# A ViT block on one core: inputs laid out on the host in the order the engines read them, in place of turns on chip

### What does this kernel compute?

```python
def reference(x, ...):
    # tokens
    patches = _patchify(x, 16)                        # (32, 36, 768)
    tokens = jnp.einsum('bnd,ed->bne', patches, W) + b
    h = jnp.concatenate([cls, tokens], axis=1) + pos_embedding      # (32, 37, 256)
    # attention
    paths = jax.nn.sigmoid(h @ Wp + bp)               # 8 heads x 5 levels
    agree = pq * pk + (1.0 - pq) * (1.0 - pk)
    sim = jnp.cumprod(agree, axis=-1).sum(axis=-1) / DEPTH          # causal mask
    attn = jax.nn.softmax(sim, axis=-1)
    h = _layernorm(h + (attn @ (h @ Wv)) @ Wo)
    # feed-forward
    y = silu(layernorm_affine(h) @ dequant(fc1_q, fc1_scales) + fc1_bias)
    z = y @ dequant(fc2_q, fc2_scales) + fc2_bias
    return _layernorm(h + h + 0.5 * z)
```

### What was edited?

The host now hands over the patches as (chunk, channel, 128 pixels, 2, 288 patches), the token weights as (channel, 128, 2, 256), all small vectors and the positions as one table of columns, and the other weights with their rows split over partitions. All turns and reorderings of x and of the token weights on chip are gone. Chunk 0 is projected channel by channel, chunks 1 to 3 whole; the token weights are loaded by ScalarE's queue, the patches by SyncE's. The bias loads stand behind the weights on ScalarE's queue. The dequantising of the feed-forward weights moves one round of the loop later (its second half becomes two pieces in round 3). The diff, cut:

```diff
-    KEEP_BUSY = {"before the first half": 14, "before the second half": 4}
+    KEEP_BUSY = 12
...
-        x_rows = sb("x_rows", [HR, 2 * C, PATCH * IMG])
-        x_pat = sb("x_pat", [HR, 2, GRID, PATCH * PATCH])
-        xT = sb("xT", [128, KT, 2, GRID, HR])
-        w_rows = sb("w_rows", [128, E2, PATCH_DIM])
-        wT = sb("wT", [128, KT, D])
-        pos_rows = sb("pos_rows", [T, D])
+        xT = sb("xT", [128, CHUNKS, C, KC, CP])
+        wT = sb("wT", [128, C, KC, D])
         N_VEC = 4 * E2 + FB
-        vec_rows = sb("vec_rows", [N_VEC, 128])
-        vec_cols = sb("vec_cols", [128, N_VEC])
-        tokb_col, cls_col, gamma_col, beta_col = (vec_cols[:, i * E2:(i + 1) * E2] for i in range(4))
-        b1_col = vec_cols[:, 4 * E2:N_VEC]
+        columns_sb = sb("columns_sb", [128, N_VEC + E2 * T])
+        tokb_col, cls_col, gamma_col, beta_col = (columns_sb[:, i * E2:(i + 1) * E2] for i in range(4))
+        b1_col = columns_sb[:, 4 * E2:N_VEC]
+        pos_col = columns_sb[:, N_VEC:].rearrange("p (e t) -> p e t", e=E2)
...
-        def first_half_bank(chunk, e):
-            return ((bank_p, bank_o), (bank_z, bank_w))[chunk][e]
+        def token_bank(chunk, e):
+            return ((bank_p, bank_o), (bank_z, bank_w), (bank_z, bank_z), (bank_z, bank_z))[chunk][e]
...
-            def x_block(n):
-                half, c = divmod(n, C)
-                src = x[half * HALF:(half + 1) * HALF, c].rearrange("b (g i) w -> b g (i w)", i=PATCH)
...
+            def patch_block(chunk, c):
+                sp.dma_start(xT[:, chunk, c], patches_in[chunk, c]).then_inc(x_in[chunk][c], 16)
+
+            for ih in range(KC):
+                sp.dma_start(xT[:, 0, 0, ih], patches_in[0, 0, :, ih]).then_inc(x0_in[ih], 16)
+            patch_block(0, 1)
+            patch_block(0, 2)
             for c in range(C):
-                x_block(C + c)
-            sp.dma_start(wo[:], Wo.rearrange("(e p) n -> p e n", p=128)).then_inc(wo_in, 16)
-            sp.dma_start(q1[:], fc1_q.rearrange("(g p) n -> p g n", p=128)).then_inc(q1_in, 16)
+                patch_block(1, c)
+            sp.dma_start(wvp[:], wvp_in_rows).then_inc(wvp_in, 16)
+            for chunk in (2, 3):
+                for c in range(C):
+                    patch_block(chunk, c)
+            sp.dma_start(wo[:], wo_in_rows).then_inc(wo_in, 16)
+            sp.dma_start(q1[:], fc1_q).then_inc(q1_in, 16)
             sp.dma_start(s1[:].rearrange("p g n -> p (g n)"),
                          fc1_scales.rearrange("(o g) n -> o (g n)", o=1).broadcast_to([128, G1 * F])).then_inc(s1_in, 16)
-            sp.dma_start(q2[:], fc2_q.rearrange("(g p) n -> p g n", p=128)).then_inc(q2_in, 16)
+            sp.dma_start(q2[:], fc2_q).then_inc(q2_in, 16)
             sp.dma_start(s2[:].rearrange("p g n -> p (g n)"),
                          fc2_scales.rearrange("(o g) n -> o (g n)", o=1).broadcast_to([128, G2 * D])).then_inc(s2_in, 16)
...
-            def keep_busy(when):
-                for i in range(KEEP_BUSY[when]):
+            def keep_busy():
+                for i in range(KEEP_BUSY):
                     pe.transpose(bank_z[:, (i % 4) * 128:(i % 4 + 1) * 128], ident[:], ident[:])
 
-            def turn_weight(c):
+            def turn_weights_of_subsets():
+                pe.wait_ge(weight_set, 5)
+                pe.transpose(bank_w[:, 0:1], weight_row[:].rearrange("o i a b -> o (i a b)"),
+                             ident[0:1, 0:1]).then_inc(weight_psum, 1)
+
+            def first_products():
+                for ih in range(KC):
+                    pe.wait_ge(w0_in[ih], 16)
+                    pe.wait_ge(x0_in[ih], 16)
+                    for e in range(E2):
+                        mm(token_bank(0, e)[:, 0:CP], wT[:, 0, ih, e * 128:(e + 1) * 128], xT[:, 0, 0, ih],
+                           start=(ih == 0), stop=False)
+
+            def more_products(c):
                 pe.wait_ge(w_in[c], 16)
-                if c > 0:
-                    pe.wait_ge(xT_act, c)
-                for i in range(2):
...
+                pe.wait_ge(x_in[0][c], 16)
                 for e in range(E2):
-                    pe.transpose(vec_bank[:, e * T:(e + 1) * T], pos_rows[:, e * 128:(e + 1) * 128], ident[0:T, 0:T])
-                at = E2 * T
-                pe.transpose(vec_bank[:, at:at + N_VEC], vec_rows[:], ident[0:N_VEC, 0:N_VEC])
...
+                    for ih in range(KC):
+                        last = mm(token_bank(0, e)[:, 0:CP], wT[:, c, ih, e * 128:(e + 1) * 128], xT[:, 0, c, ih],
+                                  start=False, stop=(c == C - 1 and ih == KC - 1))
+                    if c == C - 1:
                         last.then_inc(tok_psum, 1)
 
-            def first_products():
-                pe.wait_ge(wT_ready, 1)
-                for k in range(2):
...
+            def project(chunk, e, at=range(KT), turn=None, turn_at=KT):
+                for k in at:
+                    c, ih = divmod(k, KC)
                     if k == turn_at:
                         turn_normed(turn)
-                    if e == 0 and c == 2 and k >= KT - 2:
-                        pe.wait_ge(xT_act if k % 2 else xT_dve, 2 * C)
-                    last = mm(bank_z[:, 0:CP], wT[:, k, e * 128:(e + 1) * 128], patches(k, c), start=(k == 0),
-                              stop=(k == KT - 1))
-                last.then_inc(tok_psum, 1)
+                    if e == 0 and ih == 0:
+                        pe.wait_ge(x_in[chunk][c], 16)
+                    last = mm(token_bank(chunk, e)[:, 0:CP], wT[:, c, ih, e * 128:(e + 1) * 128], xT[:, chunk, c, ih],
+                              start=(k == 0), stop=(k == KT - 1))
+                    if k == KT - 1:
+                        last.then_inc(tok_psum, 1)
...
-                    pe.wait_ge(wvp_in, 16 * N_WVP_IN)
-                    pe.wait_ge(posb_step, E2)
+                    pe.wait_ge(wvp_in, 16)
...
-                if t == 0:
-                    pe.wait_ge(xT_act, 2 * C - 1)
-                    pe.wait_ge(xT_dve, 2 * C - 1)
-                else:
+                if t > 0:
                     pe.wait_ge(exp_ready, t)
-                if t == 1:
-                    pe.wait_ge(xT_act, 2 * C)
-                    pe.wait_ge(xT_dve, 2 * C)
...
             pe.wait_ge(ident_set, 2)
-            turn_block(0)
-            turn_weight(0)
-            turn_vectors()
+            keep_busy()
+            turn_weights_of_subsets()
             first_products()
-            turn_weight(1)
-            project_channel(0, 1, outputs=(0,))
-            turn_block(1)
...
+            more_products(1)
+            more_products(2)
+            project(1, 0, at=range(0, 3))
             values_and_signs(0)
-            turn_block(C + 1)
-            project_channel(2, 1, outputs=(0,))
+            project(1, 0, at=range(3, KT))
+            pe.wait_ge(weight_ready, 1)
+            project(1, 1, at=range(0, 4))
             for a in range(LAST):
                 turn_phi(a)
                 if a == 0:
-                    project_channel(2, 1, outputs=(1,))
+                    project(1, 1, at=range(4, KT))
                 if there(a - 1):
                     weigh(a - 1)
                 score(a)
...
                 if a in TURN_AT and a > 3:
                     turn_normed(TURN_AT[a])
                 if a == 0:
-                    pe.wait_ge(exp_ready, 1)
-                    turn_block(C + 2)
                     pe.wait_ge(hT_ready, E2 + 1)
                     project(2, 0)
...
-            pos_flat = pos.rearrange("o t d -> (o t) d")
-            act.dma_start(pos_rows[0:32], pos_flat[0:32]).then_inc(pos_in, 16)
-            act.dma_start(pos_rows[32:T], pos_flat[32:T]).then_inc(pos_in, 16)
-            for i, vec in enumerate((tok_b.rearrange("(e p) -> e p", p=128),
-                                     cls_token.rearrange("o q (e p) -> (o q e) p", p=128),
-                                     ln_gamma.rearrange("(e p) -> e p", p=128),
-                                     ln_beta.rearrange("(e p) -> e p", p=128))):
-                act.dma_start(vec_rows[i * E2:(i + 1) * E2], vec).then_inc(vec_in, 16)
-            act.dma_start(vec_rows[4 * E2:N_VEC], fc1_bias.rearrange("(f p) -> f p", p=128)).then_inc(vec_in, 16)
+            for ih in range(KC):
+                act.dma_start(wT[:, 0, ih], tok_in[0, :, ih]).then_inc(w0_in[ih], 16)
+            act.dma_start(columns_sb[:], columns_in).then_inc(columns_in_sem, 16)
+            for c in range(1, C):
+                act.dma_start(wT[:, c], tok_in[c]).then_inc(w_in[c], 16)
             act.preload_act_table(ACT.Exp)
 
-            def later_loads():
-                act.wait_ge(bias_step, 1)
-                for part in range(PARTS):
...
+            act.wait_ge(bias_step, 1)
+            for part in range(PARTS):
+                act.dma_start(bias_f[32 * part:32 * part + 1], bp.rearrange("(o n) -> o n", o=1)).then_inc(bias_in, 16)
```

(192 more changed lines are left out.)

30 lines of the change are left out of this document (removed).

### Where does the old version spend its time?

How to read it: one execution, slowest core, us unless ns; L and a number is a source line. 1 busy time by engine, 2 the same in 40 slices (tenths; PEclk the granted TensorE clock), 3 DMA queues, 4 the chain that set the end, 5 groups by cost and what they waited for, 6 DMA issues and landing times.

```text
span 154.0 us, 2927 instructions
## 1 busy us (share of the span) xinstructions
PE 146.8 (95%) x1121; PEld 117.4 (76%) x1121; DVE 82.8 (54%) x160; ACT 61.6 (40%) x133; POOL 47.0 (31%) x125
## 2 busy tenths in 40 slices
PE   6899999999999999999999999999999999999970
PEld 6668877867677896678878777887878878878860
DVE  2454466546887934779128597605778126530041
ACT  0422214522424655646566427458216532034200
POOL 5000301303162703556118117403552114630011
PEclk9999999999999999999999999999999999999997
DMA  4999999950000000000100010010010100100011
GB/s 121 303 240 241 237 263 416 369 224 0 0 0 6 4 0 4 0 9 4 34 0 0 4 34 0 0 38 0 0 34 4 34 0 2 34 8 32 0 34 34
DMA packets 5614, 10.67 MB, mean 69 GB/s; under 512 B 747, under 2 KB 4416, under 8 KB 5344
## 3 DMA queue, kind: packets, MB, share of 16 engines
q1 hardware_dynamic: 5360, 10.30, 22.4%
q10 hardware_dynamic: 240, 0.18, 0.6%
HBM read 9.26 MB, written 1.21 MB: 68 GB/s over the span
## 4 chain that ended last, share of the span: by engine, by line
PE 92%; DMA 2%; DVE 2%; issue 1%; ACT 1%; POOLq 0%; POOL 0%; ACTq 0%
PE bank_s L574 21%; PE bank_z L606 18%; PE bank_z L468 8%; PE bank_p L483 4%; PE bank_s L511 4%; PE bank_s L432 4%; PE bank_w L526 4%; PE bank_p L484 3%; PE bank_o L545 3%; PE bank_o L546 3%; PE bank_w L530 3%; DMA x_rows<-in_x 2%; PE bank_w L606 2%; PE bank_z L449 2%; PE bank_w L449 2%; PE bank_o L552 2%
## 5 line engine op out<-in xcount | busy, mean ns | idle before, releaser
L574 PE MATMUL bank_s<-hnT,w 128*128 128x256 f32 (+1 forms) x160 | 32.9, 364 | 0.0
L574 PEld LDWEIGHTS bank_s<-hnT,w 128*128 128x128 f32 x160 | 28.7, 190 | 3.8 <-ACT hnT L763 0.4
L606 PE MATMUL bank_z<-w,act 128*128 128x256 f32 x128 | 30.0, 381 | 0.0
L606 PEld LDWEIGHTS bank_z<-w,act 128*128 128x128 f32 x128 | 23.5, 190 | 3.0
L753 ACT ACTIVATE act<-bank_s,vec_cols 128x256 f32<-128x256 f32 (+1 forms) x40 | 16.1, 454 | 18.5 <-PE bank_s L574 18.5
L349 POOL TENSOR_TENSOR rstd<-var,exponents 128x3 f32<-128x3 f32 (+1 forms) x10 | 8.7, 870 | 37.2 <-DVE var L886 37.1
L873 DVE RECIPROCAL recip<-bank_w 128x222 f32<-128x222 f32 (+1 forms) x11 | 16.4, 1494 | 1.0 <-PE bank_w L530 1.0
L880 DVE BATCH_NORM_STATS2 stats<-bank_o 128x6 f32<-128x256 f32 (+1 forms) x10 | 4.3, 428 | 18.5 <-PE bank_o L546 18.4
L735 ACT ACTIVATE phi_q<-bank_p 128x222 f32<-128x222 f32 (+1 forms) x11 | 3.9, 351 | 24.8 <-PE bank_p L493 24.8
L468 PE MATMUL bank_z<-xT,wT 128*128 128x288 f32 x48 | 13.1, 416 | 0.0
L745 ACT ACTIVATE probs<-bank_s 111x888 f32<-111x888 f32 (+1 forms) x11 | 9.8, 888 | 6.6 <-PE bank_s L511 6.6
(11 more groups left out here) (121 smaller groups left out, 232.9 us busy)
## 6 DMA issues: line engine op xcount, KB each, us to landing
x_rows<-in_x SPq DMA_DIRECT2D x5, 576.0 KB, 11.6
q<-in_L_ffn_fc_q SPq DMA_DIRECT2D x2, 1024.0 KB, 19.7
s<-in_L_ffn_fc_scales SPq DMA_DIRECT2D x2, 1024.0 KB, 21.7
out<-fin SPq DMA_DIRECT2D x9, 128.0 KB, 1.7
w_rows<-in_L_tok_W SPq DMA_DIRECT2D x3, 256.0 KB, 4.8
x_rows<-in_x SPq DMA_DIRECT2D x2, 288.0 KB, 3.9
wvp<-in_L_attn_Wv SPq DMA_DIRECT2D x1, 256.0 KB, 8.6
wo<-in_L_attn_Wo SPq DMA_DIRECT2D x1, 256.0 KB, 14.7
```

Of the source, the lines that this page charges most:

```text
L574: last = mm(block[:, i], w1[:, e, f * 128:(f + 1) * 128], hnT[p % 2][:, e, 0:n], start=(e == 0), stop=(e == E2 - 1))
L606: last = mm(z_bank(b)[0:w, 0:D], act2[:, f, in_pair(b)], w2[:, f, :], start=(f == 0), stop=(f == FB - 1))
```

### How fast was the old version?

| what | value |
|---|---|
| time, median of 3 runs | 156.83 us (156.25 to 156.83) |
| the profiled execution's own time | 155.75 us |
| its span in the trace | 154.0 us |
| TensorE matmul busy | 146.8 us (95%) |
| VectorE busy | 82.8 us (54%) |
| ScalarE busy | 61.6 us (40%) |
| GpSimd busy | 47.0 us (31%) |
| chain that ended last | 92% TensorE, 2% DMA, 2% VectorE |
| granted TensorE clock, mean | 0.994 |
| L432 (turns of patches) | x72, 7.3 us busy |
| PE busy, 12 to 20 us / 25 to 60 us | 8.0 of 8 us / 35.0 of 35 us |
| DMA moved | 10.67 MB; the reads end at about 34 us |

### What was expected?

TensorE was taken to bound the kernel: score(0) 10.3 us earlier plus the last block's turn of 1.04 us made 11.3 us, less about 0.3 us for later dequantising; 156.8 - 11.0 = 145.8 us, range 143.5 to 149.5.

### What happened to the run time?

Change in run time: -5.0%.

The kernel after takes 148.48 us (median; 148.08 to 149.0 us) beside 156.83 us before (156.25 to 157.41 us): a ratio of 0.950, 95% interval 0.946 to 0.954, so 7.9 us less (7.3 to 8.5); the two medians lie 8.4 us apart. In a second comparison it took 148.23 us beside 156.58 us, a ratio of 0.948 (0.944 to 0.953). Medians are of all executions, ratios leave out those that ran over 1.5% slower than the kernel's fastest.

The account below looks back on a forecast made before the run.

Parts of the forecast that it names:

- TensorE's order sets the time: Whole kernel: TensorE makes 92% of the chain, so what counts is how much earlier it enters the attention loop.
- the start of the first values_and_signs would be set by 3.03 MB of data, at 12.3 us: Head: token weights, patch chunks 0 and 1, wvp, vectors and biases stand ahead; in after 11 to 13.5 us, estimate 12.3.
- 15 of 0.255 us: Head: products of chunk 0 and half a product group of chunk 1, said to fit in before the first values_and_signs.
- phi's latency: First values_and_signs to first score: phi ready after 2.65 us, score 1.27 us behind its turn; 3.9 us in place of 4.7.
- first score at 16.2 us forecast: Start of the attention loop: score(0) at 16.2 us in place of 26.54, 10.3 us earlier.
- 11.0 us forecast: Whole kernel: score(0) 10.3 us earlier and the last block's turn of 1.04 us gone, 11.3 us, less about 0.3 us.
- the later dequantising costs 0.3 us: Loop, round 2: first weights take 2.3 us on VectorE in place of 1.2, holding the second normed-token turn about 0.3 us.
- The bias pieces in time: Head: GpSimd began them at 15.05 us before; they must come earlier and were expected in time.
- an idle head might cost the granted clock: Head into loop: clock falls to half, some 25 us of TensorE work at 1.2 GHz, about 158 us; slower 0.03.

Follow-up runs that it names:

- a third run with the same loads: The kernel after with five blocks of twelve 96-column turns put back on TensorE, of the identity, results unused: 152.21 us, ratio 0.971 to the kernel before.

### Why the prediction held in direction and range, and which terms were mis-sized

**That TensorE's order sets the time was right, and it is the main cause.** The prediction took the kernel as bound by TensorE and valued the change by how much earlier the attention loop starts. The kernel got faster because TensorE starts its products earlier and no longer turns patches and weights between them. In the two traces the projection of chunk 2 starts 7.0 us earlier (29.43 to 22.39 us), the end comes 6.8 us earlier, and between them the pieces are nearly the same. The gain is made up so: the first product starts at 4.38 in place of 8.11 us (3.7 us); behind it TensorE had five blocks of patch turns (each of 12 turns and 0.99 to 1.05 us, 5.1 us in all), two blocks of weight turns (0.9 us) and a wait of 0.2 us for reordered patches, all of them gone; a new wait of 2.6 us for token weights takes from this. That makes 7.3 us, against 7.0 us in the traces; the first products took 0.2 to 0.3 us longer than before. With four blocks of turns put back behind that wait the kernel took 152.2 us in place of 148.2 to 148.5, 3.7 to 4.0 us more for 4.05 us of turns, while a fifth block placed in the wait was free. That shows what the turns behind the first product cost; the 3.7 us of its earlier start are read from the two traces alone.

**Turns alone are not the whole cause.** When 4.9 us of TensorE's turns were cut from the kernel before, with its loads and reorderings kept, it took 154.6 us beside 157.4: 2.4 us less by the ratio. In their place had come waits for VectorE's reordered patches and copies and for tokens, 1.6 us more than before; another 0.9 us of the loss is in no row of waits. VectorE's reordering waited in turn for the rows of the image, once for 2.5 us.

**That the start of the first values_and_signs would be set by 3.03 MB of data, at 12.3 us, missed in the kernel after.** The last of these data is the weight `wvp`; it landed at 13.5 us, 1.2 us behind the forecast, and at 13.6 us in a second trace. values_and_signs began at 14.8 and 13.9 us: in the first trace TensorE, not the data, was late. It had stood still for 2.6 us (1.7 us in the second) until the token weights of channel 1 came, a wait that the prediction doesn't have. That wait was one of order and not of the total rate: when the second group of products could have started, at 6.7 us, 1.3 MB had moved, and only 1.1 MB stood ahead of it in the order of need. But its weights were on ScalarE's queue, beside a queue of SyncE with patches for later products. The DMA page of the kernel after from 7 to 8 us, by queue (packets, MB, share of the 16 engines; q10 is the queue that carries ScalarE's loads):

```profile
q1 hardware_dynamic: 104, 0.21, 61.7%
q10 hardware_dynamic: 90, 0.15, 43.6%
```

So three fifths of the bytes went to patches that weren't waited for yet, and the weights landed 7.1 us after their issue. The Trainium skill, "DMA: Bandwidth & Descriptors", section "Queues, rings and completion order", says that each DMA engine takes turns between the queues it has work for, a packet at a time; the 104 packets beside 90 agree. With these weights on SyncE's queue in front of their patches the wait fell from 2.6 us to 0.5 us and in a second run to none, values_and_signs began at 12.5 and 12.9 us, and the time was 147.2 us in both. There `wvp` landed at 12.3 and 12.7 us, so that the data came when the prediction had them, and in the second run TensorE, through with its products at 12.60 us, idled 0.27 us before values_and_signs; the profile names no releaser, and the landing fits. With the table of columns moved behind the weights instead, `wvp` landed at 13.5 us and values_and_signs began at 13.7 us, although the second group of products had started by 8.0 us. So the landing of `wvp` is the next limit, right behind the wait for the weights. By the slices of the DMA rate 3.3 to 3.5 MB had moved when it landed in the order of need and 3.6 to 3.8 MB in the kernel after, not the 3.03 MB of the forecast, which were in at 12.0 us in its first trace.

**The price of a product was half of what it should be.** The prediction counted "15 of 0.255 us", but 0.255 us is one of the two instructions that each float32 product stands for: the row of 3.06 us has x12 for a projection of six products. The products before the first values_and_signs take 7.3 us, not 3.8, so that even without waits for loads they fill the time from 4.4 to 11.7 us by themselves, and leave 0.6 us for waits before 12.3 us. That the need order came out near 12.3 us is thus partly luck: its data and its products ended within 0.3 us of each other, and the prediction had only one of the two. And between the first values_and_signs and the first score nine products stand, 4.5 us. The prediction let phi's latency rule there and took 3.9 us; it was 5.8 us (14.76 to 20.53 us), with phi ready 0.95 us before TensorE got to its turn. This step cost 1.9 us, the late start 2.5 us; together they are the 4.3 us between the first score at 16.2 us forecast and 20.5 us found.

**Why the time missed by 2.7 us only.** 145.8 us were forecast and 148.5 measured, inside the range of 143.5 to 149.5 us. In the pair of traces the gain was 6.8 us, 4.2 us short of the 11.0 us forecast. The medians lie 8.4 us apart, 1.6 us more, by the chance of which executions were traced: the one of the kernel before (155.75 us) lay 1.1 us below the median of its timed runs, the one of the kernel after (149.0 us) 0.5 us above. About a microsecond of the 4.2 is the late landing of weights in the first trace (9.3 us beside 8.4 and 8.1 us in two other traces of the same loads). So the range held with some luck, and the size of the gain was overrated by about 3 us: 7.9 us by the ratio, not 11.0.

**That the later dequantising costs 0.3 us was right.** In the kernel after the weight load of the second turn of normed tokens waited for VectorE's `n`, which stood behind 2.28 us of dequantising; the timeline at that place:

```profile
42.74 1.22 PE L404 MATMUL bank_z<-xT,wT 128*128 128x288 f32 x4
44.04 0.20 PEld L482 LDWEIGHTS bank_o<-ident,n 128*128 128x128 f32 x2 [0.54 <-DVE n L766]
```

The lead over the kernel before went from 7.1 us ahead of this turn (44.87 to 37.77 us) to 6.8 us behind it (51.27 to 44.48 us).

**The bias pieces in time: right.** GpSimd began them at 9.9 us (15.1 before) and was done by 11.3 us, ahead of values_and_signs.

**That an idle head might cost the granted clock was the way to a slower kernel; it didn't come.** The granted clock is on record at 1.00, the 2.4 GHz level, from 4 to 10 us, the wait of 2.6 us included, and the mean of the run was 0.991.

### What carries over to other kernels?

Where one engine fills the chain, value a change by the work that leaves that engine's order, and count its instructions from the xN of a row against the loops of the program before pricing one product. A load that is needed first should stand first on the queue that carries its rivals: on a second queue it shares the DMA engines with whatever the first one has already asked for. Here that was worth about 1 us. If a step is fed by another engine, taking the step away alone turns it into a wait for the feeder; moving the layout to the host took both.

### What did the runs show of the hardware?

- The same loads of the same program landed at 8.4 and 9.3 us, and at 8.1 us in a third run with the same loads: start-ups of two single traces differ here by a microsecond without any cause in the program.
- The first product passes after the start took 0.48 us each in some executions and 0.24 us in others. A pass is one of the two instructions of a float32 product. In the kernel after this lasted for one to two passes, in the run with the table of columns moved for seven (until 7.9 us), though the granted clock reads 1.00 in all these slices:

```profile
4.00:5.00 1.00, 1.00 (x4) 0.68 (x3) 0.16 (x1) 0.45 (x1) 0.00 (x0) 1.00 0.89 280
5.00:6.00 1.00, 1.00 (x4) 0.69 (x3) 0.00 (x0) 0.00 (x0) 0.00 (x0) 1.00 1.07 237
6.00:7.00 1.00, 1.00 (x4) 0.71 (x3) 0.00 (x0) 0.00 (x0) 0.00 (x0) 1.00 0.80 271
```

  These are the windows of that run (stretch, its length, then busy time and instructions of TensorE's matmuls, its weight loads, VectorE, ScalarE and GpSimd, the granted clock, the DMA share and GB/s). A stretch counts every instruction that touches it: four of TensorE's here, six from 5 to 6 us in the kernel after. A factor of two is that between the two clock levels, but no row shows the lower one, so the cause stays open.
- In both traces of the kernel after the DMA rate falls to about 200 GB/s from 5 to 6 us (194 and 197) and again from 9 to 10 us (237 and 224); with the table of columns moved the first dip was shallower (237) and didn't go, and with the weights in the order of need it stood at 7 to 9 us (135 and 189 GB/s in one run, 204 and 199 in the other). Its cause wasn't found.
